# Graph attention layer: one gathered tile in 96 fetched by 128 single-row loads that ScalarE issues

### What does this kernel compute?

```python
Q_h, K_h, V_h = x @ Wq + bq, x @ Wk + bk, x @ Wv + bv      # (6250, 8, 12) each
E = edge_attr @ We + be                                    # (206250, 8, 12)
score = K_h[src] * Q_h[dst] / sqrt(12) * E
score = exp(clip(score.sum(-1, keepdims=True), -5.0, 5.0))
msg = V_h[src] * score
wV = segment_sum(msg, dst, N)
Z = segment_sum(score, dst, N)
out = layernorm(x + wV / (Z + 1e-06))
```

### Which lines change?

The loop of every engine is unrolled to 24 groups in place of 12 (16 bodies; the first stands outside the loop, the loop has 15). In each of the 15 loop bodies the last group uses a buffer of its own, `kv_far`, in place of the ring's; GpSimd gathers three of its four tiles. The fourth tile (128 edges, one tile in 96) is fetched by ScalarE: in steps 1 to 22 of the body it reads source indices from SBUF into registers, 2 in step 1 and 6 in each of the 21 steps after it, and issues for each index one load of the table's row (768 bytes, written as two halves) to its partition of `kv_far`. VectorE waits for the 3 gathers and for all 128 rows before it uses the group. ScalarE also waits once, before its loop, until the table is written.

```diff
+BODY = 2 * KV_SLOTS
+BODIES = LOOP_END // 2
 KV_SLOT_GROUPS = [len(range(s, GROUPS, KV_SLOTS)) - (s < X_GROUPS) for s in range(KV_SLOTS)]
-POOL_FIRST = X_GROUPS + KV_SLOTS
-POOL_LOOP = (GROUPS - POOL_FIRST) // KV_SLOTS
+KV_SLOT_GROUPS[KV_SLOTS - 1] = len(range(KV_SLOTS - 1, GROUPS, BODY))
+FAR_TILE = GROUP_TILES - 1
+ACT_ROWS = [6 if 2 <= k < BODY - 1 else 2 if k == 1 else 0 for k in range(BODY)]
+FAR_GATHERED = 64 + 16 * FAR_TILE * (BODIES - 1)
...
+        kv_far = sb("kv_far", [P, GROUP_TILES, 2 * DIM])
+        far_src_sb = sb("far_src_sb", [1, (BODIES - 1) * P], int32)
...
-        def kv_uses(i, u):
-            return i + (1 if u >= X_GROUPS else 0)
-        def kv_of(i, u, k=0):
-            return x_kv[u + k] if isinstance(i, int) and 0 <= KV_SLOTS * i + u + k < X_GROUPS else kv[(u + k) % KV_SLOTS]
+        def is_far(i, u, half, k=0):
+            if isinstance(i, int):
+                return (KV_SLOTS * i + u + k) % BODY == BODY - 1
+            return (KV_SLOTS * half + u + k) % BODY == BODY - 1
+        def kv_of(i, u, half, k=0):
+            if is_far(i, u, half, k):
+                return kv_far
+            if isinstance(i, int) and 0 <= KV_SLOTS * i + u + k < X_GROUPS:
+                return x_kv[u + k]
+            return kv[(u + k) % KV_SLOTS]
+        def wait_gathered(eng, i, u, half):
+            if is_far(i, u, half):
+                eng.wait_ge(far_gathered, 64 + 16 * FAR_TILE * (i // 2 if isinstance(i, int) else body_of[eng]))
+            elif u == KV_SLOTS - 1:
+                eng.wait_ge(kv_ready[u], 64 * (i // 2 + 1 if isinstance(i, int) else body_of[eng] + 1))
+            else:
+                eng.wait_ge(kv_ready[u], 64 * (i + (1 if u >= X_GROUPS else 0)))
+        def wait_far_rows(eng, p, i, u, half):
+            if not isinstance(i, int) and is_far(i, u, half):
+                uses = p * (BODIES - 1) + body_of[eng]
+                eng.wait_ge(far_rows_act, 16 * sum(ACT_ROWS) * uses)
+        def load_rows(eng, rows, p, i, u, half):
+            k = KV_SLOTS * half + u
+            if not rows[k]:
+                return
+            body = body_of[eng]
+            if sum(rows[:k]) == 0:
+                eng.wait_ge(msg_ready, p * GROUPS + BODY * body)
+            first = sum(rows[:k])
+            _, values = nc.values_load_multi_w_load_instructions(
+                far_src_sb[0:1, bass.ds(P * body + (first - P), rows[k])], engines=[eng.engine],
+                min_val=0, max_val=NODES - 1,
+                skip_runtime_bounds_check_because="an index of a node, as those that GpSimd gathers by")
+            for n, value in enumerate(values):
+                row = first + n
+                yield kv_far[row:row + 1, FAR_TILE, :].rearrange("p (a b) -> p a b", a=2), \
+                    kv_table[bass.ds(value, 1), :].rearrange("p (a b) -> p a b", a=2)
+        body_of = {}
         def all_groups(eng, step, first, last):
-            for g in range(first, KV_SLOTS * LOOP_START):
-                step(g // KV_SLOTS, g % KV_SLOTS)
-            with eng.Fori(LOOP_START, LOOP_END) as i:
-                for u in range(KV_SLOTS):
-                    step(i, u)
-            for g in range(KV_SLOTS * LOOP_END, last + 1):
-                step(g // KV_SLOTS, g % KV_SLOTS)
+            for g in range(first, BODY):
+                step(g // KV_SLOTS, g % KV_SLOTS, None)
+            with eng.Fori(1, BODIES) as body:
+                body_of[eng] = body
+                for half in range(2):
+                    for u in range(KV_SLOTS):
+                        step(2 * body + half, u, half)
+            for g in range(BODY * BODIES, last + 1):
+                step(g // KV_SLOTS, g % KV_SLOTS, None)
...
-                def gather(s):
+                def gather(g, tiles, buffer, gathered):
                     pool.wait_ge(idx_ready, group_count)
                     pool.reg_add(group_count, group_count, 1)
-                    for j in range(GROUP_TILES):
+                    for j in range(tiles):
                         nc.gpsimd.indirect_dma_start(
-                            out=kv[s][:, j, :], out_offset=None, in_=kv_table,
-                            in_offset=bass.IndirectOffsetOnAxis(ap=idx[s][:, j:j + 1], axis=0),
-                        ).then_inc(kv_ready[s], 16)
-                for g in range(X_GROUPS, POOL_FIRST):
-                    gather(g % KV_SLOTS)
-                with pool.Fori(0, POOL_LOOP) as i:
-                    for u in range(KV_SLOTS):
-                        pool.wait_ge(msg_ready, p * GROUPS + i * KV_SLOTS + (POOL_FIRST - KV_SLOTS + u + 1))
-                        gather((POOL_FIRST + u) % KV_SLOTS)
-                for g in range(POOL_FIRST + KV_SLOTS * POOL_LOOP, GROUPS):
-                    pool.wait_ge(msg_ready, p * GROUPS + (g - KV_SLOTS + 1))
-                    gather(g % KV_SLOTS)
+                            out=buffer[:, j, :], out_offset=None, in_=kv_table,
+                            in_offset=bass.IndirectOffsetOnAxis(ap=idx[g % KV_SLOTS][:, j:j + 1], axis=0),
+                        ).then_inc(gathered, 16)
+                def gather_group(g):
+                    if g >= X_GROUPS + KV_SLOTS:
+                        pool.wait_ge(msg_ready, p * GROUPS + (g - KV_SLOTS + 1))
+                    if g % BODY == BODY - 1:
+                        gather(g, GROUP_TILES, kv_far, far_gathered)
+                    else:
+                        gather(g, GROUP_TILES, kv[g % KV_SLOTS], kv_ready[g % KV_SLOTS])
+                for g in range(X_GROUPS, BODY):
+                    gather_group(g)
+                with pool.Fori(1, BODIES) as body:
+                    for k in range(BODY):
+                        pool.wait_ge(msg_ready, p * GROUPS + BODY * body + (k - KV_SLOTS + 1))
+                        if k == BODY - 1:
+                            gather(k, FAR_TILE, kv_far, far_gathered)
+                        else:
+                            gather(k, GROUP_TILES, kv[k % KV_SLOTS], kv_ready[k % KV_SLOTS])
+                for g in range(BODY * BODIES, GROUPS):
+                    gather_group(g)
...
-                        if kv_of(i, u) is kv[u]:
-                            dve.wait_ge(kv_ready[u], 64 * kv_uses(i, u))
+                        if isinstance(i, int) and 0 <= KV_SLOTS * i + u < X_GROUPS:
+                            dve.wait_ge(x_kv_ready, u + 1)
                         else:
-                            dve.wait_ge(x_kv_ready, u + 1)
+                            wait_gathered(dve, i, u, half)
+                            wait_far_rows(dve, p, i, u, half)
...
+            act.wait_ge(far_src_ready, 16)
+            for h in range(2):
+                act.wait_ge(kv_written[h], 16 * (CHUNKS // 2))
...
-                    if exists(i, u) and exists(i, u, KV_SLOTS) and kv_of(i, u) is kv[u]:
-                        act.wait_ge(kv_ready[u], 64 * kv_uses(i, u))
+                    if exists(i, u) and exists(i, u, KV_SLOTS) and not (isinstance(i, int) and 0 <= KV_SLOTS * i + u < X_GROUPS):
+                        wait_gathered(act, i, u, half)
                         copy_indices(u, KV_SLOTS * i + (u + KV_SLOTS))
+                    if half is not None:
+                        for to, row in load_rows(act, ACT_ROWS, p, i, u, half):
+                            act.dma_start(to, row).then_inc(far_rows_act, 16)
...
+        "far_src": src_pad.reshape(GROUPS, GROUP_TILES, TILE)[2 * BODY - 1::BODY, FAR_TILE].reshape(1, -1),
```

More of the change, by code:

```diff
@@ L50, with gnn_resnorm @@
 SCALE = HEAD_DIM ** -0.5
+assert LOOP_START == 2 and LOOP_END % 2 == 0 and sum(ACT_ROWS) == P
 assert TILES % GROUP_TILES == 0 and NODES % NODE_TILES == 0 and LAST_WINDOW + WINDOW <= NODES_PAD
 assert PIECES * PIECE + REST_PARTITIONS * PIECE_TILES == NODES and PIECES == GROUPS // KV_SLOTS - 1
-def gnn_resnorm(nc, x_tiles, x_nodes, edge_tiles, src, dst, first_dst, weights, out):
+def gnn_resnorm(nc, x_tiles, x_nodes, edge_tiles, src, far_src, dst, first_dst, weights, out):
     fp32 = mybir.dt.float32
@@ L208, in gnn_resnorm @@
         kv_ready = [sem(f"kv_ready{s}") for s in range(KV_SLOTS)]
+        far_gathered = sem("far_gathered")
+        far_src_ready = sem("far_src_ready")
+        far_rows_act = sem("far_rows_act")
         edge_ready = [sem(f"edge_ready{s}") for s in range(SLOTS)]
@@ L343, in _ @@
                          ).then_inc(rest_residual_ready, 16)
+            sp.dma_start(far_src_sb[:, :], far_src).then_inc(far_src_ready, 16)
             sp.sem_inc(out_written, 16)
@@ L359, in store_piece, with step @@
                                  ).then_inc(out_written, 16)
-                def step(i, u):
+                def step(i, u, half):
                     if has_piece(i) and u == 0:
@@ L458, in _ @@
                 nc.gpsimd.inc_swdge_sem(kv_ready[half:], [64 * n for n in KV_SLOT_GROUPS[half:]], mode="sub")
+                nc.gpsimd.inc_swdge_sem([far_gathered], [FAR_GATHERED], mode="sub")
```

(8 more changed lines are left out.)

### Where does the old version spend its time?

One profiled execution on the slowest core, in us unless ns is written; L12 is line 12 of the kernel. 1 busy time (PEld: TensorE's weight loads), 2 busy tenths in 40 slices (PEclk: granted clock), 3 DMA queues, 4 the chain that ended last, 5 costly groups with the idle time before them and its releaser, 6 DMA issues.

```text
span 2053.4 us, 41667 instructions
## 1 busy us (share of the span) xinstructions
PE 1797.7 (88%) x8326; PEld 1578.3 (77%) x8326; DVE 1193.0 (58%) x3301; ACT 437.7 (21%) x1772; POOL 1535.9 (75%) x1621
## 2 busy tenths in 40 slices
PE   7599999889888888888888888888888888889886
PEld 5499999777777777777777777777777777777775
DVE  5666666555555555555555555555555555555555
ACT  3311222122222212222211222221222222122222
POOL 6777777777777777777777777777777777777775
PEclk9855555555555555555555555555555555555555
DMA  6655555555555455555455554545555545555553
GB/s 219 185 154 143 149 146 145 134 138 135 134 133 136 135 133 135 137 135 133 134 136 133 138 134 135 135 132 137 135 137 135 135 132 133 137 136 134 136 133 83
DMA packets 210711, 284.30 MB, mean 138 GB/s; under 512 B 59083, under 2 KB 142422, under 8 KB 210678
## 3 DMA queue, kind: packets, MB, share of 16 engines
q0 software_dynamic: 76864, 157.00, 28.8%
q1 hardware_dynamic: 133814, 126.94, 22.5%
HBM read 272.70 MB, written 11.00 MB: 138 GB/s over the span
## 4 chain that ended last, share of the span: by engine, by line
POOL 45%; issue 18%; PE 12%; DMA 11%; DVE 9%; DVEq 3%; POOLq 1%; ACT 1%; SPq 0%; ACTq 0%
POOL kv L439 45%; DMA kv<-kv_table,idx 11%; PE banks L898 5%; PE banks L928 3%; PE banks L916 2%; DVE score L678 2%; DVE msg L630 2%; DVEq L669 2%; DVE prod L648 2%; PE banks L836 1%; DVE hot_bf L608 1%; PE banks L856 1%; DVE prod L663 1%; DVE acc L673 0%; POOLq L437 0%
## 5 line engine op out<-in xcount | busy, mean ns | idle before, releaser
L439 POOL DMA_INDIRECT kv<-kv_table,idx x1580 | 1503.1, 951 | 491.2 <-issue 422.4
L898 PE MATMUL banks<-w_all,edge 97*128 97x96 f32 x3224 | 797.2, 428 | 156.3 <-DVE prod L663 150.0
L898 PEld LDWEIGHTS banks<-w_all,edge 97*128 97x128 f32 x3224 | 719.3, 327 | 186.9 <-issue 162.0
L928 PEld LDWEIGHTS banks<-hot,msg 128*104 128x104 f32 x3224 | 650.0, 292 | 96.6 <-issue 69.0
L928 PE MATMUL banks<-hot,msg 128*104 128x32 f32 x3224 | 594.3, 348 | 7.2 <-DVE msg L630 6.4
L648 DVE TENSOR_TENSOR prod<-kv,banks 128x384 f32<-128x384 f32 x395 | 218.1, 552 | 552.2 <-DMA kv<-kv_table,idx 550.0
L916 PE MATMUL banks<-q_diag,hot_t 128*128 128x384 bf16 x1209 | 466.7, 524 | 3.2 <-ACT hot_t L796 1.7
L807 ACT ACTIVATE msg<-clipped 128x32 f32<-128x32 f32 x403 | 92.5, 229 | 1040.7 <-DVE clipped L692 997.3
L630 DVE TENSOR_TENSOR msg<-kv,msg 128x384 f32<-128x384 f32 x395 | 217.8, 551 | 36.4 <-ACT msg L807 34.7
L663 DVE TENSOR_TENSOR prod<-prod,banks 128x384 f32<-128x384 f32 x403 | 221.6, 550 | 10.6
L916 PEld LDWEIGHTS banks<-q_diag,hot_t 128*128 128x128 bf16 x1209 | 159.9, 148 | 80.1 <-issue 73.0
(11 more groups left out here) (88 smaller groups left out, 395.6 us busy)
## 6 DMA issues: line engine op xcount, KB each, us to landing
edge<-in_edge_tiles SPq DMA_DIRECT2D x403, 192.0 KB
q_diag<-q_table SPq DMA_DIRECT2D x1612, 18.0 KB
kv<-kv_table,idx POOLq DMA_INDIRECT x1580
kv_table<-kv_stage SPq DMA_DIRECT2D x10, 480.0 KB, 3.6
q_table<-q_parts SPq DMA_DIRECT2D x10, 360.0 KB, 2.5
x_buf<-in_x_tiles SPq DMA_DIRECT2D x10, 240.0 KB, 3.6
x_res<-in_x_nodes SPq DMA_DIRECT2D x32, 71.2 KB
out_nodes<-normed SPq DMA_DIRECT2D x32, 71.2 KB
```

What stands on the lines that cost most here:

```text
L439: nc.gpsimd.indirect_dma_start(out=kv[s][:, j, :], out_offset=None, in_=kv_table, in_offset=bass.IndirectOffsetOnAxis(ap=idx[s][:, j:j + 1 ...
L898: last = nc.tensor.matmul(e_ps[b1][:, j * DIM:(j + 1) * DIM], edge[s1][:, j * TILE:(j + 1) * TILE], w_edge, start=True, stop=True)
L928: last = nc.tensor.matmul(sum_ps[b1], msg[b1][:, j, :], hot[slot(u, -1)][:, j, :], start=(j == 0), stop=(j == GROUP_TILES - 1))
```

### What were the times without the change?

| | before |
|---|---|
| median of 3 executions | 2056.7 us (2054.01 to 2058.96) |
| profiled execution | 2055.3 us, span 2053.4 us |
| PE busy (TensorE matmul) | 1797.7 us, 88% |
| PEld busy (weight load) | 1578.3 us, 77% |
| POOL busy (GpSimd) | 1535.9 us, 75% |
| DVE busy (VectorE) | 1193.0 us, 58% |
| ACT busy (ScalarE) | 437.7 us, 21% |
| DMA, mean over the span | 138 GB/s |

### What was expected?

The prediction took GpSimd's gathers, one every 1.253 us, to bound the kernel: 15 fewer save 18.8 us and leave 2038 us. With 1 to 3 us likely for disturbed groups it forecast 2040 us, range 2034 to 2110.

### Did it help?

New time over old: 0.9963, so close to no change.

| | before | after |
|---|---|---|
| median of 5 executions | 2056.7 us (2054.01 to 2058.96) | 2048.4 us (2045.29 to 2051.29) |
| profiled execution, span | 2053.4 us | 2049.4 us |
| gathers on GpSimd | 1580 | 1565 |
| mean of one gather | 951 ns | 960 ns |

The ratio of after to before is 0.9963, with a 95% interval of 0.9951 to 0.9974: 7.6 us faster, some 8 by the medians. The change is small, 0.4%, but the interval lies clear of 1; it is less than half of the 18.8 us of the gathers that were taken away. The two profiled executions are nearer to each other than the medians: their spans differ by 4.0 us.

What follows compares the result with a forecast made beforehand.

Steps and rivals of the forecast that it cites:

- The change takes 15 times 1.253, 18.8 us: Main stage on GpSimd: one gather fewer in each of 15 bodies, at 1.253 us each, saves 18.8 us, leaving 2038 us.
- The margin of 1 to 3 us: Whole kernel: likely 1 to 3 us above the sum, as late rows or issues shared with SyncE disturb a few groups.
- Six rows cost ScalarE an estimated 3.4 us and fit: ScalarE's loaded steps: 0.84 + 6 x 0.43 = 3.4 us for six rows, within about 4.0 us free.
- The path on which ScalarE would have set the pace at 5.5 us a step: ScalarE's loaded steps: 0.6 us a row, 0.45 us more in 315 steps, end near 2195 us; slower given 0.35.
- Rows landing late disturb a few groups: Groups using fetched rows: late rows were one reason for expecting the kernel 1 to 3 us above the sum.

### Why the prediction came out on the right side and twice too large

**The main cause: the gathers that are left became longer, because VectorE's message product now meets more of them.** GpSimd sets the pace in both kernels. The change took 15 gathers of 1.25 us from it, 18.8 us, and the kernel won about 8 (2056.7 to 2048.4 us, ratio 0.9963). In the traces the time by which gathers exceed the median one rose from 9.0 to 18.3 us, and gathers that end 0.82 us after a message product account for 6.2 and 15.6 us of it. With that product reading the exponentials from PSUM in place of SBUF, the changed kernel took 2036.7 us (ratio 0.9896, by the ratios 14 us less), and the kernel before 2052.5 us (ratio 0.9980), 4 to 6 us less; no gather was lengthened by a message product any more, and the change was then worth 15.8 us.

**What happens.** The message product multiplies the V rows by the exponentials, both in SBUF. A gather that starts at least 0.05 us after it, while it runs, ends 0.82 us after the product's end: so did all 70 such gathers of the changed kernel's trace, which took up to 1.30 us in place of 0.95. The two longest took 1.60 and 1.44 us: a sum with both operands in SBUF was running when they started, and the product came right behind it. Where gather and product begin almost together (the product from 0.05 us before to 0.085 us after) the gather mostly keeps its length, in 42 of 50 cases, and then it is often the product that takes up to 0.63 us in place of 0.55. Two other products of the same size (K rows by Q, and that by the edges' values), which read one operand from PSUM, ran through the beginning of 228 gathers in the changed kernel's trace; 4 of those were lengthened, by 0.1 us together, and none of the 148 that started at least 0.05 us behind such a product. The Trainium skill, page "SBUF — State Buffer", section "Who interferes with whom", states that a VectorE instruction with two SBUF inputs contends with a GpSimd instruction that reads SBUF, and one with at most one SBUF input does not, outside the 2-port modes. The traces agree with both halves: after the change the product ran through the beginning of 122 gathers, 80 of them were lengthened, and the lengthening that ends with this product was 15.6 us; with one operand moved to PSUM it met 128 and none was lengthened. The comparison that makes the one-hot rows, with both operands in SBUF, goes on lengthening gathers there: 21 of 21 that started at least 0.05 us behind it.

**Why it happens more often.** Before, VectorE waited in almost every group for the rows just gathered, so its message product often fell at the same place between the gathers: 155 of 403 began 0.30 to 0.45 us after a gather had, too late to stop it and over before the next, and the product ran through the beginning of 62 gathers. After, VectorE finds its rows ready in almost half of the groups (its waits for gathered rows fell from 483.5 to 242.5 us between 400 and 1900 us), is less in step with GpSimd (74 of 403 in that place), and meets 122. That the one follows from the other is argued: with the rows landing where nobody reads them VectorE waited in most groups again, and met 126. Three parts of the change share in the loss. The loop unrolled to 24 groups with its own buffer, and nothing else, took 1.0009 of the time before, 2 us more. Taking the 15 gathers then gave 14.8 us, while the lengthening rose by 3.6 us, so the removal itself seems to spoil some of its gain, though 4 us is about what the two intervals leave open. There the gathers met are hardly more (71), but 17 of them were held for longer, by a message product close behind another instruction of VectorE. The rows of ScalarE cost 5.3 us more (0.9937 without them, 0.9963 with them); the lengthening between the two traces differs by 2.9 us.

**"The change takes 15 times 1.253, 18.8 us": the step that failed.** The count was right and 1.253 us was the measured spacing. The error was to take the spacing as a constant of GpSimd, when it had 0.95 of work in it that VectorE can stretch. The missing term is +9.3 us of lengthening (18.3 less 9.0). In the profiled executions 3 ns on the median gather (4.7 us in all; the other traces with this loop have 946 or 947 ns) and a first gather 1 us later make up the rest: -18.8 + 9.3 + 4.7 + 1.0 is -3.8, and the last gather ended at 2034.9 us in place of 2039.0. The medians are 8 us apart, not 4: the 4.7 us belong to the one profiled execution, and without them the sum is -8.5. The margin of 1 to 3 us that the prediction set aside, for rows landing late, was for the wrong thing and too small.

**"Six rows cost ScalarE an estimated 3.4 us and fit": nearly right.** Over 255 steps with six rows, 3.6 us passed on average from the end of the index copy to the end of the sixth issue, 3.0 to 4.2; the issues take 2.36 us of it and the loading of six indices 0.5 to 1.55 us. With the 1.03 us of ScalarE's other work that is 4.6 us of GpSimd's 5.0. Three loaded steps in a stretch where the kernel was catching up were 4.4 us long on average. The path on which ScalarE would have set the pace at 5.5 us a step, with 0.6 us a row and 0.84 us on top, did not come about: 0.6 us a row was all. (Its end was put near 2195 us; 0.45 us in 315 steps on top of 2056.7 us is 2198.)

**"Rows landing late disturb a few groups": they did, and it cost nothing that the times show.** VectorE stood 5.3 us at each far group, all of it absorbed, since GpSimd has buffers for twelve groups and ran on. With the rows landing in a buffer that nobody reads and no wait for them, the kernel took 0.9965 of the time before, the same as with the stops.

**What stays open.** Whether the row loads slow GpSimd in a way other than through the message product: with the exponentials in PSUM, ratios of 0.9896 with rows and 0.9878 without have intervals that overlap. Why the rows raise the meetings from 71 to 122 was not isolated; that ScalarE's exponential comes later, and the message with it, is only argued. Which other products with two operands in SBUF are worth moving was not tried.

### What carries over to other kernels?

When an engine sets the pace with back-to-back instructions, its spacing is not a constant: look at the spread of its durations, and at what the other engines do at the start of the long ones, before multiplying a count by a mean. An operand moved to PSUM was worth 14 us here, more than the 8 us of the change that was studied. And before shifting work beside such an engine, ask what keeps the others in step with it now: here the wait for the gathered rows probably did, and the change loosened it.

### What did the runs show of the hardware?

- An indirect gather that starts at least 0.05 us after a VectorE product with both operands in SBUF, and still meets it 0.15 us into itself, ends 0.82 us after the product (0.81 to 0.84 us in 70 of 70 in the changed kernel's trace); an undisturbed one takes 0.946 us. By 0.946 less 0.82 it is stopped some 0.13 us after its start, an estimate. Products of the same size with one operand in PSUM, in the same position, lengthened none of 148.
- The product can be the one that waits: of the 50 message products that began from 0.05 us before a gather to 0.085 us after its start, 25 took 0.58 to 0.63 us in place of 0.55. With one operand in PSUM none took over 0.56 us.
- A single-row load of 768 bytes costs ScalarE 0.39 us of issue time (2.36 us for six, the mean of 255), the same order as the 0.43 us of SyncE for a load of 32 rows.
- At the turn of the loop of 24 groups VectorE stood 3.1 to 3.8 us with nothing in the profile to wait for, 14 times, and with the loop of 12 never. Instruction packets rose from 22 to 298 in the DMA table. GpSimd did not stop there; whether these stops shift VectorE against the gathers was not isolated. The line is from the timeline of the changed kernel, at the turn near 870 us:

```profile
871.70 0.29 DVE L674 TENSOR_TENSOR hot_bf<-window_ids,rel 128x128 bf16<-128x128 f32 x1 [3.37 <-issue]
```
